# A two-layer graph and scan kernel: every fourth adjacency block kept transposed between the layers

**Trace summary.** One profiled execution on the slowest core, in us unless ns is written; L12 is line 12 of the kernel. 1 busy time (PEld: TensorE's weight loads), 2 busy tenths in 40 slices (PEclk: granted clock), 3 DMA queues, 4 the chain that ended last, 5 costly groups with the idle time before them and its releaser, 6 DMA issues.

```text
span 3249.3 us, 42552 instructions
## 1 busy us (share of the span) xinstructions
PE 3057.6 (94%) x13504; PEld 1827.7 (56%) x13504; DVE 2776.2 (85%) x2520; ACT 2504.0 (77%) x2956; POOL 796.3 (25%) x600
## 2 busy tenths in 40 slices
PE   4999999999999999999999999999999999999865
PEld 4665555555555655555655555655556555565422
DVE  7988888888888888870169999999999999999987
ACT  5899999999999999993466666667666676666642
POOL 3400000000000000000024444444444444444444
PEclk9999999999999999999999999999999999999978
DMA  7576666666667666665576766667776777667522
GB/s 223 162 207 191 197 197 196 192 199 189 201 195 208 194 197 200 195 179 163 177 247 250 269 254 249 249 241 277 260 248 248 257 267 262 246 242 264 204 90 83
DMA packets 329551, 696.18 MB, mean 214 GB/s; under 512 B 13865, under 2 KB 48178, under 8 KB 313010
## 3 DMA queue, kind: packets, MB, share of 16 engines
q1 hardware_dynamic: 329394, 694.28, 65.2%
HBM read 684.79 MB, written 9.44 MB: 214 GB/s over the span
## 4 chain that ended last, share of the span: by engine, by line
PE 33%; issue 29%; ACT 16%; POOL 12%; DVE 8%; SPq 1%; DMA 1%; ACTq 0%; POOLq 0%; DVEq 0%
PE ps_layer L470 14%; POOL y L783 10%; ACT edge L275 7%; ACT edge L269 7%; PE ps_layer L1123 6%; PE ps_layer L458 6%; PE ps_layer L1109 4%; DVE hs L1057 3%; ACT edge L261 1%; DVE adj_slot L337 1%; PE ps_layer L1158 1%; POOL whole L794 1%; PE ps_layer L1166 1%; DMA adj_slot<-in_adj_dram 1%; SPq L182 0%
## 5 line engine op out<-in xcount | busy, mean ns | idle before, releaser
L470 PE MATMUL ps_layer<-edge,msg 128*128 128x512 f32 x2048 | 939.7, 603 | 34.7 <-DVE yt L349 33.3
L1123 PE MATMUL ps_layer<-whole,h 128*128 128x512 f32 x2048 | 968.7, 596 | 0.0
L946 ACT ACTIVATE whole<-ps_layer 128x512 f32<-128x512 f32 x1024 | 555.9, 594 | 533.9 <-PE ps_layer L1109 533.0
L343 DVE SCALAR_TENSOR_TENSOR edge<-edge 128x2048 f32<-128x2048 f32 x256 | 600.0, 2344 | 156.0 <-ACT edge L275 155.9
L783 POOL TENSOR_TENSOR y<-y,hc 128x1024 f32<-128x1024 f32 x224 | 528.2, 2358 | 780.2 <-DVE hc L1066 779.9
L1057 DVE TENSOR_TENSOR_SCAN hs<-da,state,ps_layer 128x512 f32<-128x512 f32 x512 | 626.1, 1264 | 52.6 <-ACT da L930 44.2
L1109 PEld LDWEIGHTS ps_layer<-ident,adj_slot 128*128 128x128 f32 x4096 | 480.4, 142 | 279.8 <-issue 257.9
L470 PEld LDWEIGHTS ps_layer<-edge,msg 128*128 128x128 f32 x2048 | 376.3, 194 | 420.3 <-issue 418.7
L337 DVE SCALAR_TENSOR_TENSOR adj_slot<-adj_slot 128x2048 f32<-128x2048 f32 x256 | 588.4, 2298 | 17.4 <-DMA adj_slot<-in_adj_dram 16.2
L458 PEld LDWEIGHTS ps_layer<-ident,adj_slot 128*128 128x128 f32 x4096 | 468.0, 143 | 176.0 <-issue 86.3
L1109 PE MATMUL ps_layer<-ident,adj_slot 128*128 128x128 f32 x4096 | 543.9, 277 | 11.3 <-issue 7.6
(11 more groups left out here) (93 smaller groups left out, 1369.4 us busy)
## 6 DMA issues: line engine op xcount, KB each, us to landing
adj_slot<-in_adj_dram SPq DMA_DIRECT2D x512, 1024.0 KB, 5.8
bc_sb<-bc_rows SPq DMA_DIRECT2D x128, 1024.0 KB, 6.4
x_both<-in_x_dram SPq DMA_DIRECT2D x16, 256.0 KB, 6.3
out_dram<-x_both SPq DMA_DIRECT2D x16, 256.0 KB, 6.1
og<-out_dram SPq DMA_DIRECT2D x16, 256.0 KB, 7.0
out_dram<-og SPq DMA_DIRECT2D x16, 256.0 KB, 11.9
bc_rows<-xp SPq DMA_DIRECT2D x16, 64.0 KB, 2.2
b_bc<-in_L_gnn_B_dram SPq DMA_DIRECT2D x1, 512.0 KB, 15.9
```

The lines of the kernel that those rows point to most:

```text
L343: nc.vector.scalar_tensor_tensor(out=e, in0=e, scalar=2.0, in1=e, op0=ALU.subtract, op1=ALU.mult).then_inc(expo_done, 1)
L470: ins = nc.tensor.matmul(acc, msg[:, j, :], edge[:, k % EDGES, b * GR:(b + 1) * GR], start=(j == 0), stop=(j == N // P - 1))
L946: nc.scalar.activation(whole[:, k % 2, b, :], bank(b % 2), ACT.Identity).then_inc(kept, 1)
L1123: ins = nc.tensor.matmul(acc, h2[:, j, :], whole[:, k % 2, b, :], start=first, stop=last)
```

**Timings so far.**

| what | value |
|---|---|
| median of 3 executions | 3257.53 us (3257.5 to 3262.78) |
| profiled execution, its own time | 3251.05 us |
| span of its trace | 3249.3 us |
| busy over the span | PE 94%, DVE 85%, ACT 77%, PE weight loads 56%, POOL 25% |
| mean granted clock of PE | 0.976 |
| DMA | 696.18 MB, of which 9.44 MB written; mean 214 GB/s |

**Task.**

```python
def sensitivity(r, mu, sigma):                 # mu = 1, sigma = 0.5
    return exp(-(1.0 / r - 1.0 / mu) ** 2 / (2.0 * sigma * sigma))

# layer 1
h = maximum(layernorm(x), 0.0)
msg = h @ W + B
x = x + where(adj < 1.0, sensitivity(adj), 0.0) @ msg
# layer 2
h = maximum(layernorm(x), 0.0)
g = relu(adj @ h @ gcn_w + gcn_b)
g = layernorm(g) * ln_g + ln_b
x = x + mamba(g)       # projection, 4-tap convolution, scan over the 8192 rows with 16 states, gate, projection
```

**Modification.** A step whose number k leaves 3 when divided by 4 is called raw. In layer 1 PE transposes a raw step unmasked, straight after its load; DVE copies both halves from PSUM to a new SBUF buffer `stage` (two of them), a DMA stores `stage` in HBM (`rows_turned`, 64 blocks of 1 MB), and DVE writes the masked block from `stage` to `edge`, on which one logarithm of 2,048 elements runs. Masks of the plain steps move ahead by one or two steps, in raw steps ACT's second exponential goes ahead of the logarithm, and the first half of a raw step has PSUM banks of its own. In layer 2 a raw step is loaded from `rows_turned` instead of `adj`, is neither transposed nor copied, and is multiplied from its load slot. The core of the diff:

```diff
+KEEP = 4
+RAWS = K // KEEP
+def raw(k):
+    return k % KEEP == KEEP - 1
+def raw_no(g, k):
+    return RAWS * g + k // KEEP
+def plain_no(g, k):
+    return (K - RAWS) * g + (KEEP - 1) * (k // KEEP) + k % KEEP
...
+    stage = sb("stage", [P, 2, JB * GR])
...
-    turn_ps = ps[:, 0:4 * BANK].rearrange("p (s c) -> p s c", s=2)
+    turn_ps = [ps[:, 0:2 * BANK], ps[:, 2 * BANK:4 * BANK], ps[:, 6 * BANK:8 * BANK]]
...
+    def slot_of(g, k, s):
+        own_banks = raw(k) and s == 0 and not (isinstance(g, int) and g == 0 and k < K - 1)
+        return turn_ps[2 if own_banks else s]
...
+        def keep_raw(g, q):
+            n = RAWS * g + q
+            sp.wait_ge(copied, 2 * n + 2)
+            sp.dma_start(rows_turned[g, q], stage[:, q % 2]).then_inc(raw_kept[q % 2], 16)
...
+                if k in (0, 4):
+                    keep_raw(g - 1, 2 + k // 4)
+                if k in (8, 12):
+                    keep_raw(g, (k - 8) // 4)
...
+            if raw(k):
+                act.wait_ge(raw_masked, raw_no(g, k) + 1)
+                e = edge[:, k % EDGES, :]
+                nc.scalar.activation(e, e, ACT.Ln, bias=TINY).then_inc(ln_done, 2)
+                return
...
                 logarithm(g, k)
-                weigh(g, k - 2)
+                if not raw(k):
+                    weigh(g, k - 2)
...
+        def mask_raw(g, k):
+            c, n = K * g + k, raw_no(g, k)
+            q = k // KEEP
+            after(dve, raw_kept[q % 2], 16 * (RAWS // 2 * g + q // 2))
+            for s in range(2):
+                dve.wait_ge(turned, 2 * c + s + 1)
+                nc.vector.tensor_copy(stage[:, q % 2, s * 2 * BANK:(s + 1) * 2 * BANK], slot_of(g, k, s)
+                                      ).then_inc(copied, 1)
+            after(dve, mm_done, c - EDGES + 1)
+            dve.wait_ge(copied, 2 * n + 2)
+            a = stage[:, q % 2]
+            nc.vector.scalar_tensor_tensor(out=edge[:, k % EDGES, :], in0=a, scalar=1.0, in1=a, op0=ALU.is_lt,
+                                           op1=ALU.mult).then_inc(raw_masked, 1)
+        def masks_ahead(g, k):
+            if k % KEEP in (0, 1):
+                mask(g, k + 1)
+            if k % KEEP == 2 and k + 2 < K:
+                mask(g, k + 2)
+            if k + 2 == K and not (isinstance(g, int) and g == G - 1):
+                mask(g + 1, 0)
...
-                mask(g, k)
+                if k % KEEP in (0, 1):
+                    masks_ahead(g, k)
                 if k == LAG + 1:
                     take_y(g - 1)
                 exponent(g, k - 2)
+                if k % KEEP == 2:
+                    masks_ahead(g, k)
+                if raw(k):
+                    mask_raw(g, k)
...
         def turn(g, k):
-            c = K * g + k
-            pe.wait_ge(masked, c + 1)
+            c, n = K * g + k, raw_no(g, k)
+            first = isinstance(g, int) and g == 0
+            if raw(k):
+                pe.wait_ge(adj_here[k % SLOTS], 16 * (K // SLOTS * g + k // SLOTS + 1))
+            else:
+                pe.wait_ge(masked, plain_no(g, k) + 1)
             for s in range(2):
-                after(pe, ln_done, 2 * c + s - 1)
+                if raw(k) and s == 0 and first and k == K - 1:
+                    pe.wait_ge(msg_ready, K // 2)
+                elif raw(k) and s == 0 and not first:
+                    after(pe, copied, 2 * (n - 1) + 1)
+                elif k % KEEP == 0 and (s or (first and k)):
+                    after(pe, copied, 2 * (n - 1) + s + 1)
+                elif k % KEEP == 0:
+                    after(pe, ln_done, 2 * (c - 2) + 1)
+                else:
+                    after(pe, ln_done, 2 * c + s - 1)
                 for b in range(2):
                     for r in range(RB):
-                        ins = nc.tensor.transpose(turn_ps[:, s, b * GR + r * P:b * GR + (r + 1) * P],
+                        ins = nc.tensor.transpose(slot_of(g, k, s)[:, b * GR + r * P:b * GR + (r + 1) * P],
                                                   adj_slot[:, k % SLOTS, r, (2 * s + b) * P:(2 * s + b + 1) * P],
...
+    kept_rows = adj_slot[:, KEEP - 1].rearrange("p r c -> p (r c)")
...
+                    elif raw(k):
+                        sp.wait_ge(mm_done, K * g + k - SLOTS + 1)
                     else:
-                        sp.wait_ge(turned, JB * (K * g + k - SLOTS + 1))
-                    sp.dma_start(adj_slot[:, k % SLOTS], adj_v[g, :, :, k * CW:(k + 1) * CW]
-                                 ).then_inc(adj_here[k % SLOTS], 16)
+                        sp.wait_ge(turned, JB * (plain_no(g, k) - KEEP + 2))
+                    if raw(k):
+                        sp.dma_start(kept_rows, rows_turned[g, k // KEEP]).then_inc(adj_here[k % SLOTS], 16)
+                    else:
+                        sp.dma_start(adj_slot[:, k % SLOTS], adj_v[g, :, :, k * CW:(k + 1) * CW]
+                                     ).then_inc(adj_here[k % SLOTS], 16)
...
-                    if product_in(g):
-                        act.wait_ge(turned, JB * (K * g + k) + b + 1)
+                    if product_in(g) and not raw(k):
+                        act.wait_ge(turned, JB * plain_no(g, k) + b + 1)
...
-            pe.wait_ge(kept, JB * (K * g + k) + b + 1)
-            ins = nc.tensor.matmul(acc, h2[:, j, :], whole[:, k % 2, b, :], start=first, stop=last)
+            if raw(k):
+                pe.wait_ge(adj_here[k % SLOTS], 16 * (K // SLOTS * g + k // SLOTS + 1))
+                rows = kept_rows[:, b * GR:(b + 1) * GR]
+            else:
+                pe.wait_ge(kept, JB * plain_no(g, k) + b + 1)
+                rows = whole[:, k % 2, b, :]
+            ins = nc.tensor.matmul(acc, h2[:, j, :], rows, start=first, stop=last)
...
-                    if product_in(g):
+                    if product_in(g) and not raw(k):
                         turn(g, k, b)
...
+        rows_turned = nc.dram_tensor("rows_turned", (G, RAWS, P, JB * GR), F32, kind="Internal").ap()
```

More of the change, by code:

```diff
@@ L104, with layer1 @@
 NEWTON = 4
-def layer1(nc, ctx, sem, x, adj, w0, b0, out, h2, adj_slot, ident, p, done):
+def layer1(nc, ctx, sem, x, adj, w0, b0, out, h2, adj_slot, ident, p, done, rows_turned):
     adj_v = adj.rearrange("(g r p) c -> g p r c", r=RB, p=P)
@@ L158, in layer1 @@
     masked = sem("masked")
+    copied = sem("copied")
+    raw_masked = sem("raw_masked")
+    raw_kept = [done["raw_kept0"], done["raw_kept1"]]
     turned = done["turned"]
@@ L206, in sync @@
                 p["load"](sp)
+            if k in (8, 12):
+                keep_raw(0, (k - 8) // 4)
         sp.wait_ge(msg_ps, K // 2)
@@ L215, in sync @@
                     keep_rows(g - 1)
+                if k in (0, 4):
+                    keep_raw(g - 1, 2 + k // 4)
+                if k in (8, 12):
+                    keep_raw(g, (k - 8) // 4)
         fetch_rows(G - 1)
+        keep_raw(G - 1, 2)
+        keep_raw(G - 1, 3)
     def keep_last_rows(sp):
@@ L268, in logarithm @@
                 act.wait_ge(turned, 2 * c + s + 1)
-                nc.scalar.activation(edge[:, k % EDGES, s * 2 * BANK:(s + 1) * 2 * BANK], turn_ps[:, s, :],
+                nc.scalar.activation(edge[:, k % EDGES, s * 2 * BANK:(s + 1) * 2 * BANK], slot_of(g, k, s),
                                      ACT.Ln, bias=TINY).then_inc(ln_done, 1)
@@ L286, in scalar @@
                 relu_turned(k - MESSAGES_AT)
+            if raw(k):
+                weigh(0, k - 2)
             logarithm(0, k)
-            if k >= 2:
+            if k >= 2 and not raw(k):
                 weigh(0, k - 2)
@@ L384, in norm_group @@
             nc.vector.tensor_scalar(h2[:, bass.ds(RB * g, RB), :], rows, 0.0, None, ALU.max).then_inc(h2_ready, 1)
+        mask(0, 0)
         for k in range(K):
-            mask(0, k)
-            if k >= 2:
+            if k < 2:
+                masks_ahead(0, k)
+            else:
                 exponent(0, k - 2)
+                masks_ahead(0, k)
+            if raw(k):
+                mask_raw(0, k)
             if k < 4:
@@ L400, in vector, with group @@
                 add_bias(k - MESSAGES_AT)
-        with dve.Fori(1, G) as g:
+        def group(g):
             for k in range(K):
-                mask(g, k)
+                if k % KEEP in (0, 1):
+                    masks_ahead(g, k)
                 if k == LAG + 1:
@@ L414, in vector @@
                     norm_group(g - 1)
+        with dve.Fori(1, G - 1) as g:
+            group(g)
+        group(G - 1)
         exponent(G - 1, K - 2)
@@ L450, in turn @@
         def turn(g, k):
-            c = K * g + k
-            pe.wait_ge(masked, c + 1)
-            for s in range(2):
-                after(pe, ln_done, 2 * c + s - 1)
+            c, n = K * g + k, raw_no(g, k)
+            first = isinstance(g, int) and g == 0
+            if raw(k):
+                pe.wait_ge(adj_here[k % SLOTS], 16 * (K // SLOTS * g + k // SLOTS + 1))
+            else:
+                pe.wait_ge(masked, plain_no(g, k) + 1)
```

(34 more changed lines are left out.)

**Outcome.** The kernel now needs 4.6% more time.

| | before | after |
|---|---|---|
| median | 3257.69 us (4 executions) | 3407.85 us (4 executions, 3403.97 to 3414.08) |
| ratio | | 1.0459, 95% interval 1.0437 to 1.0481 |
| span of the profiled execution | 3249.3 us | 3402.3 us |
| mean granted clock of PE | 0.976 | 0.944 |
| accumulator of layer 1 copied to `yt`, group 0 to group 15 | 175.0 to 1477.2 us | 212.1 to 1660.5 us |

The account below looks back on a forecast made before the run. It took PE and ACT as 97% busy in layer 1, and PE, then DVE, as the bound in layer 2. Sum: 3,257 - 17 - 43 + 15 = 3,212 us, range 3,170 to 3,255.

Parts of the forecast that it names:

- I expect 1 us of stalls per group, 15 us in all: Layer 1: added copies make DVE almost exactly full beside ACT, costing 1 us of stalls per group, 15 us in all.
- budget: Layer 1, per group: eight added copies of about 1.2 us, 9.8 us, against DVE's 10.7 us of waiting for reciprocals.
- The way to the other side: Layer 1 raw steps: ACT's logarithm waits 1.5 us behind two copies and a mask; 96 us, about 3,308 us; slower: 0.10.
- The first part: Layer 2, groups 0 and 1: PE is full and DVE isn't, so all the freed transpose time arrives, 17 us.
- The second: Layer 2, the 14 groups after: DVE bounds, and 3% of some 1,420 us is gained, 43 us.
- the wait for ACT's rates: Layer 2, DVE's longest wait, 30.2 us, for rates ACT issues between copies that wait for transposes; should mostly go.
- The stores do not bind: Layer 1: 64 stores of 1 MB raise the DMA share from 0.65 to about 0.8, which should not bind.

**Why the prediction was wrong.**

The prediction was 3,212 us, 45 less than before; measured were 3,408, 150 more.

**The main cause: where the accumulator copy stands on DVE.** In each group of layer 1 PE can begin the new group's product only when DVE has copied the old accumulator away. The change put two raw copies, the raw mask and a mask made ahead, 6.8 us of work, in front of this 0.7 us copy. PE waited 6.9 us in each of the 15 groups instead of 2.3, its product then took 5.1 to 6.7 us (3.7 to 5.4 before), and ACT, 97% busy in layer 1 before, stood 5.9 us per group. With this one copy moved ahead of the raw work, and all else as in the change, the kernel took 3294 us: 114 of the 150 us went away.

**The step that failed: "I expect 1 us of stalls per group, 15 us in all".** The cost of layer 1 was sized by how full DVE would be: 9.8 us of copies against 10.7 us of idle time per group (DVE's waits for reciprocals; all its idle time was 13.7 us, 171.75 over 12.5 groups). As a budget that was nearly sound: the copies took 1,218 ns each as estimated (1.2 us), and with the same amount of DVE work put into the kernel before, its results read by nobody, a group of layer 1 grew by 1.5 us and the kernel by 26 us (part of this was order too, since a quarter of that work stood ahead of the accumulator copy, and PE's wait for the copy grew from 2.3 to 3.8 us). But each engine works in order, and the question was what PE and ACT wait for while DVE does the added work. The Trainium skill says the same of the queues (PSUM — Partial Sum Buffer, "Engine vs sequencer instructions"): those of ScalarE, VectorE and GpSimdE are strict FIFO. The trace agrees: a finished accumulator lay ready from 889.4 us and was copied at 897.4, behind 6.8 us of other work on DVE. The diff showed this order, and the prediction has no term for the accumulator copy. Measured were 146 us in place of 15, on average 9.75 us per group. That this is close to 8 copies of 1.218 us is a coincidence: it was 5.9 us of ACT's waiting for PE and 4.0 us of its waiting for the raw mask, and with the accumulator copy moved and all eight copies still there a group was 7.3 us shorter.

**The way to the other side was half right.** The prediction gave slower by over 0.2% a chance of 0.10, and its reason was the raw mask chain (two copies and a mask ahead of ACT's logarithm), with a wait of 1.5 us in each raw step, 96 us. The logarithm of raw steps did wait for the raw mask, 1.0 us per raw step on average (4.0 per group, about 60 us in 15 groups). Its 3,308 us counts 45 us of gain in layer 2 where the sum has 60; with 60 it would be 3,293. The larger wait, ACT's for PE, was not seen. With the accumulator copy early, a wait of 2.9 us per group for the raw mask is left; what would take it away was not found.

**Group 0 was left out.** The sum had no term for it, and it became 31 us longer. DVE, now masking ahead, waited 16.7 us for the load of step 4 and 12.0 us for the first load of group 1, with work behind these masks that others needed. With these two masks put later, group 0 took 16 us less; without the stores it took 3.7 us less. The rest, some 11 us, is open.

**Layer 2: right in its mechanism, too large in its size.** The transposes' time was to arrive whole in groups 0 and 1 (17 us), and 3% of the 14 groups after (43 us), 60 in all. The first part came: from the first product to the start of group 2 it took 163.6 us instead of 179.2, 15.6 less. The second was the mis-sized one: from there to the last product it took 1392.9 us instead of 1411.9, 19 less. What follows the last product took 4 us more, which leaves 30, and putting layer 2 back alone, with layer 1 as changed, cost 32 to 42 us. DVE is nearly full there, as said; but its idle time only went from 5.9% (53.4 of 900 us) to 4.7% (42.0 of 900), 1.3% of the time and not 3%: the wait for ACT's rates fell by half only, from 30.2 to 14.3 us, and a wait for POOL (5.6 us) took some of its place.

**The stores do not bind: right.** The DMA share in layer 1 rose to 0.73, not 0.8. Without the 64 stores the kernel took 3406 us instead of 3408.

**What to carry to other kernels.**

When work is added to an engine that works in order, its idle share tells what the work costs only if nobody waits for what stands behind it. List what stands behind the new work in program order, and for each such instruction who waits for it and since when it could run; a copy that frees an accumulator belongs ahead of work that nobody is yet waiting for. And do not put an instruction that has to wait ahead of a ready one that the pacing engine needs: with a raw step's first copy, 1.2 us, placed ahead of the quadratic in four of 16 steps, and nothing else moved, a group grew by 8.1 us, over five times what 9.8 us of added DVE work cost where its results were read by nobody (1.5 us).

**What was unexpected of the hardware.**

In the changed kernel, after each of the 15 waits of 6.9 us for the accumulator copy PE's next product ran slow: 5.1 to 6.7 us for eight matmuls instead of 3.6. The windows around one wait show the granted clock (window, length, busy us of PE, weight loads, DVE, ACT and POOL; then the clock, DMA share and GB/s):

```profile
885.00:889.00 4.00, 4.00 (x17) 2.25 (x16) 3.07 (x3) 4.00 (x3) 0.00 (x0) 1.00 0.91 258
...
893.00:898.00 5.00, 0.00 (x0) 0.00 (x0) 4.99 (x3) 4.97 (x4) 0.00 (x0) 0.83 0.59 195
898.00:900.00 2.00, 1.75 (x2) 0.84 (x3) 2.00 (x2) 1.35 (x1) 0.00 (x0) 0.50 0.00 0
900.00:902.00 2.00, 2.00 (x4) 0.87 (x3) 2.00 (x2) 0.00 (x0) 0.00 (x0) 0.50 0.00 0
902.00:904.00 2.00, 2.00 (x4) 0.80 (x4) 2.00 (x2) 0.00 (x0) 0.00 (x0) 0.71 0.00 0
904.00:908.00 4.00, 4.00 (x22) 2.70 (x21) 0.71 (x1) 2.74 (x3) 0.00 (x0) 1.00 0.25 22
```

It stood at 1.00 (2.4 GHz) while PE worked, 0.50 (1.2 GHz) after PE had stood idle from 891.4 to 898.25 us, and was back at 1.00 in the window from 904 us. So the wait of 6.9 us cost PE another 2.5 (6.10 us for the product instead of 3.60). The Trainium skill (TensorE: Matmul & The Clock Gate, "Part 1: The HAM clock gate") says that "the default state is throttled, and activity releases the throttle", with these two levels. The trace agrees: both levels stand in it, the lower one right after the idle time. The length of a wait alone did not decide it: in the kernel before, eleven of fourteen waits of 2.3 us were followed by a product of about 5.3 us, while in the kernel before with DVE work alone added, of fifteen waits of 3.4 to 3.8 us only four were followed by a slow product (5.2 to 6.7 us) and eleven by one of 3.67 us. What decides it, no run here separates.

One logarithm of 2,048 elements from SBUF brought ACT nothing over two of 1,024 from PSUM. In the trace of the changed kernel ACT's start-to-start time is 1.95 us from the single logarithm to the exponential behind it (926.02 to 927.97 us) and 1.83 us from the start of a pair to the operation behind it (910.88 to 912.71 us). The exponential behind the single logarithm reads its result, while the operation behind the pair does not; whether the single one would be shorter without that was not tried.
